# Layernorms, routing and experts in 256-token tiles, placed between the steps of a recurrence

## The edit

The blocks become one. Each engine's program is a loop over the 2048 steps, and after its part of a step it takes items from two or three lanes, which are generators that say at which step an item is due. PE takes up to 6.25 matmuls a step (`FILL`; the small ones of layernorm and routing count one half) behind `inject` and, in 8 of 32 steps, four matmuls of the input projection. Experts work on tiles of 256 tokens, so their matmuls have 256 columns in place of 512, and a tile of experts is due 60 steps after its last token. A tile has 1536 such matmuls. The weights are cast once to f16 into DRAM (24 pieces of 2 MB), and all 24 are read again for each of the 8 tiles into three slots. The multiplication of the gate by the routing weight goes to POOL, which had no arithmetic before, as do the residual add, the squares and the power for the standard deviation; the sigmoid becomes a tanh; a small Silu is called at the start. After the last step the loop goes on with up to 16 matmuls a turn.

```diff
+NT = 256                      # tokens of a tile, NTILE = 8
+NP = 24                       # pieces: 16 of gate and up, 8 of down
+NS = 3                        # slots
+L_ST, L_LG, L_WB, L_TILE, L_LN2 = 8, 24, 48, 60, 24
+FILL = 6.25
+FILL_END = 16.0
+class Lane:
+    def go(self, now):
+        if self.due is None or self.due > now:
+            return False
+        self.due = next(self.gen, None)     # emits the item, then yields the next one's step
+        return True
 # PE, one step
                         for b in range(KC):
                             for g in range(4):
                                 mi = te.matmul(out=zp[t % 2][...], lhsT=h_chunk(t, b), rhs=whT16[...], ...)
-                        if t + 1 < t_steps:
+                        if t + 1 < T:
                             inject(t + 1)
+                        n = t // 32 + 1
+                        if n < T // 32 and 8 <= t % 32 < 16:
+                            xi_mm(n, t % 32 - 8)
+                    room += FILL if now < T else FILL_END
+                    while room > 0:
+                        if side.go(now):
+                            room -= 0.5
+                        elif main.go(now):
+                            room -= 1.0
+                        else:
+                            room = 0.0
+                    now += 1
 # PE, main lane of tile k: 64 units of gate and up, then 8 chunks of down
-                            for kc in range(KC):
-                                mi = te.matmul(out=ga_ps[ic % 2][:, :],
-                                               lhsT=wg16[sl][:, kc * II + 128 * ic: kc * II + 128 * (ic + 1)],
-                                               rhs=u16[:, kc * T + 512 * tt: kc * T + 512 * (tt + 1)], ...)
+                            for half in range(2):
+                                for kc in range(KC):
+                                    yield (NT * (k + 1) + L_TILE if q == 0 and half == 0 and kc == 0 else 0)
+                                    mi = te.matmul(out=pp[q % 4][:, NT * half:NT * (half + 1)],
+                                                   lhsT=wsl[n % NS][...], rhs=u16[k % 2][:, NT * kc:NT * (kc + 1)], ...)
+                        for h in range(KC):
+                            for i in range(64):
+                                yield 0
+                                mi = te.matmul(out=pp[h % 4][:, 0:NT], lhsT=wsl[n % NS][:, 128 * i:128 * (i + 1)],
+                                               rhs=act16[:, NT * i:NT * (i + 1)], start=(i == 0), stop=(i == 63), ...)
 # ACT and DVE, one step: the two tanh, or the two transposes, and then one item
+                        main.go(now) or side.go(now)                                   # ACT
+                        main.go(now) or xil.go(now) or side.go(now) or fin.go(now)     # DVE
 # POOL, a unit
+                            gp.tensor_tensor(out=s1w[q % 4][:, :], in0=s1[q % 4][:, :],
+                                             in1=wbc[k % 2][:, NT * e:NT * (e + 1)], op=OP.mult)
 # weights
-                        gp.dma_start(out=wg16[sl][...], in_=gpT[e]...)    # f32 to f16, once for each expert
+                for i in range(NP):
+                    gp.dma_start(out=w16[i], in_=moe_w[i]).then_inc(s_cast[i], 16)     # f32 to f16, DRAM to DRAM
+                for n in range(NP * NTILE):
+                    sync.dma_start(out=wsl[n % NS][:, :], in_=w16[i]).then_inc(s_wl[n % NS], 16)
```

More of the change, by code:

```diff
@@ L18, with __init__, build_nc @@
 KC = D // 128
-NTT = T // 128
 BIG = 65536.0
-FEAT = np.arange(D).reshape(4, 8, 32).transpose(1, 0, 2).reshape(D)
-def build_nc(t_steps=T):
+NT = 256
+NTILE = T // NT
+NSUB = T // 128
+HR = 512
+NP = 24
+NS = 3
+PSZ = 8192
+FEAT = np.arange(D).reshape(4, 8, 32).transpose(1, 0, 2).reshape(D)
+class Lane:
+    def __init__(self, gen):
+        self.gen = gen
+        self.due = next(gen, None)
+    def go(self, now):
[3 more added lines that the diff above has]
+        return True
+def build_nc():
     nc = bass.Bass("TRN2", target_bir_lowering=False)
@@ L50, in build_nc @@
     with es:
[L51 to L63, removed]
+        def sb(name, shape, dt):
+            return es.enter_context(nc.sbuf_tensor(name, shape, dt))
@@ L65, in sem, with psum @@
+        def psum(name):
+            return es.enter_context(nc.psum_tensor(name, [128, 512], F32))
         def sem(name):
             return es.enter_context(nc.semaphore(name))
[L68 to L100, removed]
-                    for g in range(4):
[L102 to L135, removed]
-                        for kc in range(KC):
[L137 to L151, removed]
-                    return bass.AP(h0, b, [[KC, 128], [0, 32]])
-                return bass.AP(hist, b * T + t - 1, [[KC * T, 128], [0, 32]])
-            with nc.Block() as blk:
-                @blk.tensor
-                def _(te):
-                    def inject(t):
-                        for g in range(4):
-                            te.matmul(out=zp[t % 2][32 * g:32 * g + 32, 0:256],
-                                      lhsT=bass.AP(id_sb, 32 * g + t % 32, [[128, 128], [0, 32]]),
-                                      rhs=xi[:, 256 * (t // 32): 256 * (t // 32 + 1)],
-                                      start=True, stop=False, tile_position=(0, 32 * g),
-                                      skip_group_check=True)
-                    te.wait_ge(s_h0, 1)
-                    inject(0)
-                    for t in range(t_steps):
@@ new lines, in build_nc @@
+        id_sb = sb("id_sb", [128, 128], F16)
+        invD_sb = sb("invD_sb", [128, 128], F16)
+        cidx = sb("cidx", [128, 36], F32)
+        eb_bc = sb("eb_bc", [128, NE], F32)
+        gwT16 = sb("gwT16", [128, KC * NE], F16)
+        bi_bc = sb("bi_bc", [128, 256], F32)
+        bh_bc = sb("bh_bc", [128, 256], F32)
+        warm = sb("warm", [128, 1], F32)
+        mhalf = sb("mhalf", [128, 1], F32)
+        wiT16 = sb("wiT16", [128, KC * D], F16)
+        whT16 = sb("whT16", [128, KC * D], F16)
@@ new lines, in build_nc @@
+        x16 = [sb(f"x16_{i}", [128, KC * NT], F16) for i in range(2)]
+        xi = [sb(f"xi{i}", [128, 256], F16) for i in range(2)]
+        hist = sb("hist", [128, KC * HR], F16)
+        h0 = sb("h0", [128, KC], F16)
+        zt = [sb(f"zt{i}", [128, 128], F32) for i in range(2)]
+        ru = [sb(f"ru{i}", [128, KC * NT], F32) for i in range(3)]
+        u16 = [sb(f"u16_{i}", [128, KC * NT], F16) for i in range(2)]
+        r16s = sb("r16s", [128, KC * 128], F16)
+        r2s = sb("r2s", [128, KC * 128], F16)
@@ new lines, in build_nc @@
+        st_sb = sb("st_sb", [128, 256], F32)
+        m2_sb = sb("m2_sb", [128, 128], F32)
+        rs_sb = sb("rs_sb", [128, 128], F32)
+        r16b = sb("r16b", [128, KC * NT], F16)
+        r2b = sb("r2b", [128, KC * NT], F16)
+        st2_sb = sb("st2_sb", [128, 512], F32)
+        m22_sb = sb("m22_sb", [128, 256], F32)
+        rs2_sb = sb("rs2_sb", [128, 256], F32)
+        th_sb = sb("th_sb", [128, NE], F32)
+        sc_sb = sb("sc_sb", [128, NE], F32)
+        R = [sb(f"rtR{i}", [128, 16], F32) for i in range(4)]
@@ new lines, in build_nc @@
+        G = [sb(f"rtG{i}", [128, 4], F32) for i in range(3)]
+        H = [sb(f"rtH{i}", [128, 1], F32) for i in range(2)]
+        comb16 = sb("comb16", [128, NE], F16)
+        wbc = [sb(f"wbc{i}", [128, NE * NT], F16) for i in range(2)]
+        s1 = [sb(f"s1_{i}", [128, NT], F32) for i in range(4)]
+        s1w = [sb(f"s1w{i}", [128, NT], F32) for i in range(4)]
+        act16 = sb("act16", [128, 64 * NT], F16)
+        wsl = [sb(f"wsl{i}", [128, PSZ], F16) for i in range(NS)]
+        zp = [psum(f"z{i}") for i in range(2)]
@@ new lines, in build_nc @@
+        xps = psum("xps")
+        mps = psum("mps")
+        pp = [psum(f"pp{i}") for i in range(4)]
+        s_cst, s_wi, s_wh, s_gw, s_bias = sem("cst"), sem("wi"), sem("wh"), sem("gw"), sem("bias")
+        s_x16 = [sem(f"x16l{i}") for i in range(2)]
+        s_xl = [sem(f"xl{i}") for i in range(2)]
+        s_cast = [sem(f"cast{i}") for i in range(NP)]
+        s_wl = [sem(f"wl{i}") for i in range(NS)]
+        s_h0, s_z, s_ta, s_tb, s_ha, s_hb = sem("h0r"), sem("z"), sem("ta"), sem("tb"), sem("ha"), sem("hb")
@@ new lines, in build_nc @@
+        s_xp, s_xi = sem("xp"), sem("xi")
+        s_m, s_mev = sem("m"), sem("mev")
+        s_pr, s_r2 = sem("pr"), sem("r2")
+        s_vc, s_rs, s_sub, s_un, s_u16, s_cb = sem("vc"), sem("rs"), sem("sub"), sem("un"), sem("u16r"), sem("cb")
+        s_gu, s_sl, s_sw, s_act, s_dn, s_y = sem("gu"), sem("sl"), sem("sw"), sem("act"), sem("dn"), sem("y")
+        s_var, s_var2 = sem("var"), sem("var2")
+        s_p2, s_rs2, s_sub2, s_o, s_out = sem("p2"), sem("rs2"), sem("sub2"), sem("o"), sem("out")
@@ new lines, in cols, with rep, h_chunk @@
+        def cols(t, cc, n, lo, w, width):
+            return bass.AP(t, cc * width + lo, [[t.shape[1], 128], [width, n], [1, w]])
+        def rep(t, n, lo, w):
```

(251 more changed lines are left out.)

673 lines of the change are left out of this document (290 added, 383 removed).

## The program it belongs to

```python
def reference(x, Wi, bi, Wh, bh, gate_weight, e_bias, gate_proj, up_proj, down_proj):
    # x [8, 2048, 1024]: 8 sequences of T = 2048 tokens, D = 1024
    xi = einsum('btd,hd->bth', x, Wi) + bi
    h[t] = tanh(xi[t] + h[t-1] @ Wh.T + bh)          # 2048 steps, one after the other
    x = layernorm(x + h)
    # experts, 16 of them, inner width 512
    scores = sigmoid(x @ gate_weight.T)              # 16 scores a token
    combine = weights of the 4 best experts, taken from the 2 best of 4 groups, 0 for the others
    act_e = silu(x @ gate_proj[e].T) * (x @ up_proj[e].T)
    y = sum over e of combine[:, e] * (act_e @ down_proj[e].T)   # all 16 are computed
    return layernorm(x + y)
```

## The kernel as it stood

| | before |
|---|---|
| time, median of 3 runs | 5683.46 us (5667.64 to 5943.55) |
| the profiled execution: its time, its span | 5678.54 us, 5676.9 us (core 5, the slowest) |
| PE busy, share of the span | 3959.5 us, 70% |
| DVE / ACT / POOL busy | 2085.6 / 1032.1 / 44.2 us |
| first and last second tanh of a step | 135.1 us, 3692.1 us |
| DMA, mean over the span | 15 GB/s |

### One profiled run, no edit

How to read it: one execution, slowest core, us unless ns; L and a number is a source line. 1 busy time by engine, 2 the same in 40 slices (tenths; PEclk the granted TensorE clock), 3 DMA queues, 4 the chain that set the end, 5 groups by cost and what they waited for, 6 DMA issues and landing times. The chain is left out here.

```text
span 5676.9 us, 179354 instructions; the slowest of 8 cores (5662.2 to 5676.9 us)
## 1 busy us (share of the span) xinstructions
PE 3959.5 (70%) x82290; PEld 2445.8 (43%) x82290; DVE 2085.6 (37%) x5553; ACT 1032.1 (18%) x4381; POOL 44.2 (1%) x56
## 2 busy tenths in 40 slices
PE   5666666666666666666666666622888889889882
PEld 4455445555555555555554555501333333333330
DVE  2222222222222222222222222265444444444446
ACT  0222222222222222222222222200100010001000
POOL 0000000000000000000000000000000000000000
PEclk9899999999999999999999999955999999999995
DMA  4000000000000000000000000012122121212101
GB/s 68 3 3 3 3 3 3 3 3 3 3 3 3 3 3 3 3 3 3 3 3 3 3 3 3 3 59 45 23 33 35 23 45 23 45 23 38 30 1 59
DMA packets 50515, 87.96 MB, mean 15 GB/s; under 512 B 2899, under 2 KB 36436, under 8 KB 47716
## 3 DMA queue, kind: packets, MB, share of 16 engines
q0 software_dynamic: 45888, 58.76, 6.7%
q1 hardware_dynamic: 3876, 17.73, 0.9%
HBM read 126.85 MB, written 8.39 MB: 24 GB/s over the span
## 5 line engine op out<-in xcount | busy, mean ns | idle before, releaser
L171 PE MATMUL z<-whT,hist 128*32 128x256 f16 x65504 | 2171.9, 275 | 1160.5 <-ACT hist L194 1160.5
L171 PEld LDWEIGHTS z<-whT,hist 128*32 128x32 f16 x65504 | 1562.1, 96 | 1770.4 <-ACT hist L194 1738.7
L188 DVE STREAM_TRANSPOSE zt<-z 128x128 f32<-128x128 f32 x2048 | 648.5, 317 | 2504.5 <-PE z L171 2504.5
L194 ACT ACTIVATE hist<-zt 128x4 f16<-128x4 f32 x2048 | 455.0, 222 | 2694.4 <-DVE zt L188 2694.4
L544 PE MATMUL dn<-act,wd 128*128 128x512 f16 x2048 | 485.5, 379 | 139.9 <-DVE act L586 123.4
L160 PE MATMUL z<-xi,id_sb 128*32 128x256 f16 x8192 | 580.1, 273 | 1.1 <-DVE h L186 1.1
L189 DVE STREAM_TRANSPOSE zt<-z 128x128 f32<-128x128 f32 x2048 | 563.1, 275 | 0.0
L526 PE MATMUL ga<-u,wg 128*128 128x512 f16 x2048 | 500.8, 389 | 0.0
L532 PE MATMUL up<-u,wu 128*128 128x512 f16 x2048 | 491.1, 383 | 0.0
L197 ACT ACTIVATE hist<-zt 128x4 f16<-128x4 f32 x2048 | 456.7, 223 | 0.0
L594 DVE TENSOR_TENSOR buf_u<-dn,buf_u 128x512 f32<-128x512 f32 x512 | 354.0, 692 | 216.1 <-PE dn L544 215.9
(11 more groups left out here) (94 smaller groups left out, 472.4 us busy)
## 6 DMA issues: line engine op xcount, KB each, us to landing
wg<-gpT POOLq DMA_DIRECT2D x16, 1024.0 KB, 11.1
wu<-upT POOLq DMA_DIRECT2D x16, 1024.0 KB, 16.7
wd<-dpT POOLq DMA_DIRECT2D x16, 1024.0 KB, 21.0
xbuf<-x_fm SPq DMA_DIRECT2D x8, 1024.0 KB, 5.0
outT<-och SPq DMA_DIRECT2D x8, 1024.0 KB, 3.8
x<-x_fm POOLq DMA_DIRECT2D x1, 4096.0 KB, 34.3
wiT<-wiT POOLq DMA_DIRECT2D x1, 2048.0 KB, 46.1
whT<-whT POOLq DMA_DIRECT2D x1, 2048.0 KB, 55.9
```

The source lines that it names most:

```text
L171: mi = te.matmul(out=zp[t % 2][32 * g:32 * g + 32, 0:256], lhsT=h_chunk(t, b), rhs=whT16[:, b * D + 256 * g: b * D + 256 * (g + 1)], start ...
L188: v.transpose(out=zt[0][:, :], in_=zp[t % 2][:, 0:128])._wait_ge(s_za, t + 1).then_inc(s_ta, 1)
L194: sc.activation(out=bass.AP(hist, t, [[KC * T, 128], [T, 4]]), in_=bass.AP(zt[0], 0, [[128, 128], [32, 4]]), func=AF.Tanh)._wait_ge(s_ta, ...
```

## Forecast, written ahead of the run

The prediction took a chain of 1.73 us steps, not an engine, to bound the kernel, with PE idle 0.57 us in each. Start 60, steps 3750 and tail 270 us summed to 4080 us, range 3890 to 4430.

## Measured

Change in run time: -13.0%.

The kernel takes 0.8704 of the time before (95% interval 0.8652 to 0.8757): 4940 us where it took 5676 us. (In some runs the cores of a die had a lower clock and took longer; such runs are left out of the times and ratios, and such cores of the readings.) That is faster, as forecast, but 860 us above the 4080 us of the prediction and outside its range.

What follows compares the result with a forecast made beforehand.

Steps and rivals of the forecast that it cites:

- 60 us of start: Before the first step: some 60 us, since whT no longer queues behind 4 MB of x.
- 270 of tail: After the last step: seventh tile's rest 40 us, last tile's layernorm and routing 40, matmuls 166, second layernorm and store 25.
- steps 2048 x 1.83: The recurrence: 2048 steps of 1.83 us each, 3750 us, with expert matmuls filling PE's idle time.
- the weights' mean rate: Weight loads: 400 MB a core need about 110 GB/s; first loads moved at 150 GB/s, enough but with little in hand.
- the first 316 steps: Start of the recurrence: these steps have no filler; the others, with filler, were put at about 1.85 us.
- 0.74 us free in a step: PE's free time from behind inject's issue to the next step's first matmul: 0.74 us.
- 0.675 us of filler: PE in each step: 6.25 expert matmuls of 256 columns at 0.108 us each, 0.675 us.
- such a drain: PE, between step and expert matmuls: the change of tile shape may cost a drain; no size of its own given.
- 1.85 us for a step with experts: Steps with filler: about 1.85 us, allowing for projection, seven matmuls every fourth step, less hidden weight loads and a possible drain.
- main way to a slower kernel: PE in the steps: non-overlapping fillers of 0.28 us make a step 2.74 us, kernel about 5900; slower by over 2%: 0.04.

## Looking back

### Why the prediction was right in direction and wrong in size

The direction was right, and for the reason given: the time of the post-recurrence stages goes into gaps of the steps. **The main cause of the gain is that the experts' matmuls run where PE waited for the recurrence.** Before, the experts took a stage of 1633 us of their own. In the new program, with its two losses below taken out, leaving out 9984 of 12288 expert matmuls made the kernel only 351 us shorter (4189.9 to 3838.9; 302 of it in the steps, 48 in the tail), although at a spacing of 0.109 us they are some 1090 us of PE's time, by an estimate from these numbers. Behind the last step 321 us are left of 1985 and the first step starts 92 us sooner; the steps gave 1018 us back.

The prediction summed 60 us of start, 3750 of steps and 270 of tail to 4080 us. The start took 42 us and the tail 321, which fell by 82 with the powers made multiplications. The step that failed is the term "steps 2048 x 1.83": the 2048 steps took 4575.5 us, 2.23 us each. It had nothing for two waits, and its step was too short. By size:

- **The power on GpSimd, 537 us.** The reciprocal standard deviation is a power of -0.5 on POOL, and the sum has no term for POOL's work at all. One takes 20.8 us for 128 elements a partition and 41.1 us for 256. POOL also delivers a product that DVE needs for the experts, and DVE runs in order, with the next step's transposes behind that item. So an engine off the critical path stopped the recurrence 20 times, for 419 us in all after step 256; PE was idle for 12 to 34 us in each, and the first matmuls behind it ran at a granted clock of 0.50, the 1.2 GHz level. With the powers replaced by multiplications the kernel took 4401.6 us in place of 4939.0, and no such pause was left. Setting the power's consumer 16 steps later removed only 7 of the 20 pauses (4846.5 us): the other 13 wait for the product behind the power.
- **The casts at the start, about 210 us.** The sum asked whether the weights' mean rate fits, not what 24 casts issued at once do; it gave the first 316 steps, which have no experts, 1.73 us each. For some 450 us the casts kept the DMA engines full, and PE stood still 38 times for 1.4 to 7.9 us without any wait of the program. With one cast in place of 24 the first 256 steps took 469 to 475 us in place of 660 to 680, and the kernel 4739 us. The trace points at the fetch of PE's code: each of the 38 stalls ended 1.0 to 1.5 us after a 16 KB packet of code had landed. That the casts hold up the code is read from this, and not isolated by a run of its own. The Trainium skill, "Runtime: NRT & Kernel Launch", section "Instruction fetch mechanics", calls crossing a block of code "mostly hidden": here that holds without the casts (2 stalls over 1 us from 50 to 500 us), not under them (38).
- **The step itself, 158 us.** With both losses out the steps took 3907.8 us, where the sum had 3750. The prediction put 0.74 us free in a step against 0.675 us of filler and said that it just fits; that was wrong by 0.2 us. Six matmuls of 0.109 us lengthened a step by 0.124 us, so 0.53 us were free and not 0.74. The two changes between 32-column and 128-column weights show as gaps in the timeline (no run isolates them): the first expert matmul starts 0.22 us after inject's first, though four of those last 0.11, and the next step's first comes 0.2 us after the last expert matmul's start, which should take 0.11. The forecast named such a drain as possible and set 1.85 us for a step with experts, right for six of them (1.857); but seven, or six and the projection's four, make 1.966, and with both losses out the mean after the first 256 steps was 1.93.

With both losses out the kernel took 4189.9 us, 110 us above the forecast and inside its range (537, 212 and these 110 are the 860 us that the forecast was off by); its start and tail were 18 and 30 us below their terms. Filling the steps' gaps was sound as a mechanism; what failed is that nothing else was let hold up a step: the price of an instruction that no row of the kernel before showed was taken as nothing, and so were the stalls of the first steps under the casts.

The prediction's main way to a slower kernel was that fillers don't overlap and hold PE for 0.28 us each (a figure that it read from a row of four matmuls together). It didn't come: they follow one another at 0.109 us. Nor did the weights' stream bind in the steps: taking out most expert matmuls with all loads kept brought the step back to 1.733 us. The prediction saw little in hand there, as the first loads had come at 150 GB/s; with both losses out the stream ran at 109 GB/s in the steps with the DMA engines 30% busy, and it reached 305 GB/s behind the last step when most expert matmuls were left out.

### What to carry to other kernels

When work moves to an idle engine, price its longest single instruction, not its share: in a program where every engine runs in order, that instruction holds whatever waits behind it, one engine further on too. Bulk transfers beside a latency-bound loop should be paced, and not issued all at once, if the loop's unrolled code is fetched over the same DMA engines. When filling gaps on PE, count the matmul spacing plus the two changes of tile shape; here one filler too many lengthened a step by its full 0.109 us.

### What the runs showed of the hardware

- A power on POOL costs about 162 ns for each element of a partition (20.74 us for 128, 41.11 for 256); a multiplication of the same shapes took 0.40 and 0.61 us.
- With the DMA engines full of casts (93% of 50 to 500 us), PE stalled 38 times for more than 1 us in 136 steps, and each stall ended 1.0 to 1.5 us after a 16 KB packet of code had landed; with one cast in place of 24 there were 2 in 243 steps.
- After PE had stood idle for 16.5 or 34 us it was granted 0.50 of its clock, the 1.2 GHz one of its two levels, and the next step's first 32 matmuls lasted 1.90 us in place of 1.06. The mean clock of 2100 to 2600 us was 0.93, against 1.00 with the pauses gone.
- Silu and tanh alternated on ACT through the whole kernel with a single table load, 1.28 us at the start.
